# Reordering VectorE's routing work, the value unit, the paced fills and the tile widths in an attention and expert kernel

**Profiler page.** How to read it: one execution, slowest core, us unless ns; L and a number is a source line. 1 busy time by engine, 2 the same in 40 slices (tenths; PEclk the granted TensorE clock), 3 DMA queues, 4 the chain that set the end, 5 groups by cost and what they waited for, 6 DMA issues and landing times. The chain is left out here.

```text
span 1774.7 us, 40395 instructions
## 1 busy us (share of the span) xinstructions
PE 1731.3 (98%) x15462; PEld 1524.7 (86%) x15462; DVE 1215.7 (69%) x2807; ACT 932.3 (53%) x1652; POOL 180.4 (10%) x271
## 2 busy tenths in 40 slices
PE   9989999999999999999999999999999999999997
PEld 8878888888888888888888777877899999999996
DVE  6566777677677767776775456556677777777773
ACT  4645655555555556554654435445555555555551
POOL 1111110111011001101100010000000101001000
PEclk9999999999999999999999999999999999999999
DMA  7992222222132222222215289998666666776661
GB/s 258 381 317 72 80 82 62 82 71 80 54 89 83 63 71 80 85 69 71 76 29 171 78 287 395 365 351 302 215 212 214 209 217 219 219 219 219 212 202 36
DMA packets 128189, 292.72 MB, mean 165 GB/s; under 512 B 19619, under 2 KB 42851, under 8 KB 128048
## 3 DMA queue, kind: packets, MB, share of 16 engines
q1 hardware_dynamic: 104624, 225.46, 38.0%
q0 software_dynamic: 23424, 65.30, 12.4%
HBM read 244.04 MB, written 46.66 MB: 164 GB/s over the span
## 5 line engine op out<-in xcount | busy, mean ns | idle before, releaser
L1138 ACT ACTIVATE probs<-probs,neg_max 100x726 f32<-100x726 f32 x256 | 229.1, 896 | 199.9 <-DVE neg_max L1463 199.9
L1463 DVE CUSTOM_DVE_ANT_0 probs<-bank_rows,mask_sb 100x726 f32<-100x726 f32 x256 | 222.8, 908 | 27.0 <-PE bank_rows L779 21.0
L2542 DVE TENSOR_TENSOR w_low<-stage,w_high 128x1024 fp32r<-128x1024 f32 x176 | 213.4, 1223 | 36.4 <-ACT w_high L2446 35.9
L2446 ACT ACTIVATE w_high<-stage 128x1024 fp32r<-128x1024 f32 x176 | 183.8, 1057 | 34.5 <-DMA stage<-in_L_ffn_w 34.2
L2298 PE MATMUL bank_rows<-h_high,w_high 128*128 128x256 f32 x704 | 196.5, 279 | 0.0
L2298 PE MATMUL bank_rows<-h_low,w_high 128*128 128x256 f32 x704 | 196.5, 279 | 0.0
L2298 PE MATMUL bank_rows<-h_high,w_low 128*128 128x256 f32 x704 | 196.5, 279 | 0.0
L2469 ACT ACTIVATE gelu<-bank_rows,biases 128x256 f32<-128x256 f32 x176 | 82.4, 475 | 215.3 <-PE bank_rows L2298 182.3
L791 PEld LDWEIGHTS bank_rows<-ident,probs 100*120 100x120 f32 (+1 forms) x1536 | 155.8, 157 | 35.7 <-ACT probs L1138 26.1
L791 PE MATMUL bank_rows<-ident,probs 100*120 100x100 f32 (+1 forms) x1536 | 166.4, 258 | 18.2 <-ACT probs L1138 18.1
L1144 ACT ACTIVATE p_t<-bank_rows 121x1200 f32<-121x1200 f32 x128 | 149.0, 1164 | 60.5 <-PE bank_rows L791 60.4
(11 more groups left out here) (245 smaller groups left out, 3876.7 us busy)
## 6 DMA issues: line engine op xcount, KB each, us to landing
stage<-in_L_ffn_w SPq DMA_DIRECT2D x240, 512.0 KB, 4.5
plain_w<-in_L_ffn_w SPq DMA_DIRECT2D x15, 2048.0 KB, 12.2
expert_in_rows<-filling POOLq DMA_DIRECT2D x8, 3341.0 KB, 22.0
router_rows<-in_gate_rows POOLq DMA_DIRECT2D x112, 200.0 KB, 3.6
ctx_raw<-in_ctx SPq DMA_DIRECT2D x16, 720.0 KB, 4.7
ctx_raw<-in_ctx SPq DMA_DIRECT2D x15, 724.0 KB, 4.5
xs_sb<-expert_in_rows SPq DMA_DIRECT2D x11, 514.0 KB, 5.1
b_sb<-in_L_ffn_b SPq DMA_DIRECT2D x19, 256.0 KB
```

The source lines that it names most:

```text
L1138: nc.scalar.activation(p, p, ACT.Exp, bias=neg_max[:, h:h + 1], scale=-1.0, accum_out=exp_sum[:, h:h + 1]).then_inc(probs_ready, 1)
L1463: nc.vector.tensor_tensor_reduce(out=pieces(probs[:, q, :]), in0=slots_of(q)[0:S, :, 0:PIECE], in1=pieces(mask_sb[:]), scale=-1.0, scalar= ...
L2446: nc.scalar.activation(hi, src, ACT.Copy).then_inc(chunk_hi[which], 1)
L2542: nc.vector.tensor_tensor(lo, src, hi.bitcast(F32), ALU.subtract).then_inc(chunk_lo[which], 1)
```

**Timings so far.**

| | before |
|---|---|
| median of 3 runs | 1777.09 us |
| profiled execution, its own time | 1776.47 us |
| its span | 1774.7 us |
| TensorE busy | 1731.3 us (98%) |
| VectorE busy | 1215.7 us (69%) |
| ScalarE busy | 932.3 us (53%) |
| GpSimd busy | 180.4 us (10%) |
| mean busy share of the DMA engines, 85 to 100 us | 0.96 |

**Task.**

```python
x = x + tanh(g_xattn) * attn(layernorm(x), ctx, mask)          # softmax(q k^T * scale + mask) v, then Wo
x2 = layernorm(x)
gates = softmax(x2 @ gate_w + gate_b)                          # 8 experts
vals, idx = top_k(gates, 2)
h = gelu(gelu(x2 @ w1 + b1) @ w2 + b2) @ w3 + b3               # for each expert
x = x + tanh(g_ffn) * sum(vals * h[idx])
```

**Modification.** The order of several pieces of work on VectorE, ScalarE and TensorE changes; the amount of arithmetic does not. VectorE takes the norm of the input two batches ahead and the output norm in stage 0 rather than stage 1, and "choose" behind the scores of stage 3 rather than ahead of them. In even bodies the value unit V2 and the pair count go ahead of the queries. The fills are released at other counts of scored heads: five in batch 0, three after the first scores of batch 1, which wait for batch 1's mask. The first two tiles of context columns are 122 and 120 wide rather than 121 and 121. In the last body the early expert's products are grouped differently around the transposes, and in the expert blocks GpSimd's waits before the indirect additions move.

```diff
@@ -22,7 +22,7 @@
 PAIRS = 2
 HQ = P // HD
 NT = 6
-TT = 121
+TT = 122
 EVEN = T // 2 + T // 2 % 2
 HALVES = [(0, EVEN), (EVEN, T - EVEN)]
 PIECES, PIECE, PIECE_STEP, SLOT = 3, 242, 240, 256
@@ -30,7 +30,7 @@
 TP = PIECES * PIECE
 assert PIECE_STEP * (PIECES - 1) + PIECE == T
 PIECE_ORDER = ((2, 0, 1), (1, 2, 0))
-TILES = [(0, 121), (121, 121), (242, 120), (362, 120), (482, 120), (602, 120)]
+TILES = [(0, 122), (122, 120), (242, 120), (362, 120), (482, 120), (602, 120)]
 SCALE = float(HD) ** -0.5
 EPS = 1e-5
 E, HID = 8, 1024
@@ -53,6 +53,7 @@
 TPB = BLOCK // P
 BIG = float(np.finfo(np.float32).max)
 NEVER = -BIG
+FILL_AFTER = (1, 3, 5, 7, 9, H + 1, H + 3, H + 5)
 
 
 PRODUCTS = ((0, 0), (0, 1), (1, 0))
@@ -206,7 +207,7 @@
 EVEN_BODY = ("A3", "V3", "Y", "V4", "V5",
              "A0", "K31", "V0", "K00", "K10",
              "A1", "K20", "V1", "XT", "K01", "K11",
-             "A2", "K30", "Q01", "CNT", "V2", "K21")
+             "A2", "K30", "V2", "CNT", "Q01", "K21")
 ODD_BODY = ("A3", "V3", "Y", "V4", "V5",
             "A0", "K31", "Q23", "V0", "K00",
             "A1", "K20", "V1", "XT", "K10", "K01",
@@ -536,8 +537,8 @@
                            ).then_inc(router_loaded[k], 16)
 
         for e in range(E):
-            pool.wait_ge(scored, 11 * e // 4 + 1)
-            if e == E - 1:
+            pool.wait_ge(scored, FILL_AFTER[e])
+            if FILL_AFTER[e] == H + 1:
                 for k in range(ROUTER_SLOTS):
                     load_router(k)
             pool.dma_start(xs_dram[e * REGION:(e + 1) * REGION, :].rearrange("(t p) d -> p t d", p=P),
@@ -969,17 +970,14 @@
             attend(b, b, odd, 2)
             keys(b, n, 3, 0)
             transpose_probs(b, 6)
+            values(b, 2)
+            transpose_probs(b, 7)
+            count_pairs(b, t)
             if odd:
-                values(b, 2)
-                transpose_probs(b, 7)
-                count_pairs(b, t)
                 keys(b, n, 1, 1)
             else:
                 name = "Q01" if b < B - 2 else "Q"
                 queries(b, name, QUERY_TILES[name])
-                transpose_probs(b, 7)
-                count_pairs(b, t)
-                values(b, 2)
             keys(b, n, 2, 1)
 
         def last_body(b, odd):
@@ -1023,13 +1021,13 @@
 
             scores(b, 3)
             attend(b, b, odd, 2)
+            early_first(6, FRONT)
+            early_first(6, BACK)
+            transpose_probs(b, 6)
             router_logits(b, t)
-            early_first(6, FRONT)
-            transpose_probs(b, 6)
-            early_first(6, BACK)
             early_first(7, FRONT)
+            early_first(7, BACK)
             transpose_probs(b, 7)
-            early_first(7, BACK)
             count_pairs(b, t)
             project_o(b + 1, range(0, DT - 1))
             pe.wait_ge(early.raw, HT // 2)
@@ -1225,6 +1223,8 @@
             exps(b, 2)
             exps(b, 3)
             copy_probs(b, 0)
+            if b + 2 < B:
+                rstd_start(0, b + 2)
             copy_probs(b, 1)
             rstd_start(1, t)
 
@@ -1241,16 +1241,12 @@
                 ctx_high(n, 2)
                 copy_probs(b, 3)
                 ctx_high(n, 3)
-                if b + 2 < B:
-                    rstd_start(0, b + 2)
                 second_copy(t)
                 keys_high(b, n, 0, 0)
             else:
                 ctx_high(n, 2)
                 ctx_high(n, 3)
                 copy_probs(b, 3)
-                if b + 2 < B:
-                    rstd_start(0, b + 2)
                 second_copy(t)
                 keys_high(b, n, 0, 0)
                 keys_high(b, n, 1, 0)
@@ -1276,12 +1272,11 @@
             exps(b, 14)
             exps(b, 15)
             copy_probs(b, 6)
+            copy_probs(b, 7)
             if odd:
-                copy_probs(b, 7)
                 keys_high(b, n, 1, 1)
             else:
                 queries_high(b, "Q01" if b < B - 2 else "Q")
-                copy_probs(b, 7)
             keys_high(b, n, 2, 1)
 
         def last_body(b):
@@ -1741,58 +1736,53 @@
             ctx_low(n, 0)
             ctx_low(n, 1)
             recips(b, 0)
+            if b + 2 < B:
+                norm_in(b + 2)
             residual(b, t)
             residual_add(b, t)
             values_out(b, odd, 4)
+            norm_out(t)
             values_out(b, odd, 5)
 
             scored_around(b, 1, b, b, 0)
             keys_low(b, b, 3, 1)
-            norm_out(t)
+            dots(t, (0,))
             if b + 2 < B:
-                norm_in(b + 2)
+                ln_apply(0, b + 2, x_ln[:], xn[:], xn_ready)
+            recips(b, 1)
             if odd:
                 queries_low(b, "Q23")
-                recips(b, 1)
                 ctx_low(n, 2)
                 ctx_low(n, 3)
-                dots(t, (0,))
-                if b + 2 < B:
-                    ln_apply(0, b + 2, x_ln[:], xn[:], xn_ready)
+                dots(t, (1,))
                 values_out(b, 1 - odd, 0)
-                dots(t, (1, 2))
+                dots(t, (2,))
                 keys_low(b, n, 0, 0)
             else:
-                recips(b, 1)
                 values_out(b, 1 - odd, 0)
                 ctx_low(n, 2)
                 ctx_low(n, 3)
-                dots(t, (0,))
-                if b + 2 < B:
-                    ln_apply(0, b + 2, x_ln[:], xn[:], xn_ready)
+                dots(t, (1,))
                 keys_low(b, n, 0, 0)
-                dots(t, (1, 2))
+                dots(t, (2,))
                 keys_low(b, n, 1, 0)
 
             scored_around(b, 2, b, b, 1)
             keys_low(b, n, 2, 0)
+            dots(t, (3, 4))
             recips(b, 2)
-            dots(t, (3, 4))
             values_out(b, 1 - odd, 1)
             dots(t, (5, 6, 7))
             biased(t)
             less_max(t)
             keys_low(b, n, *((1, 0) if odd else (0, 1)))
-            choose(t)
             keys_low(b, n, 0 if odd else 1, 1)
 
             scored_around(b, 3, b, b, 2)
             keys_low(b, n, 3, 0)
+            choose(t)
             recips(b, 3)
-            if odd:
-                values_out(b, 1 - odd, 2)
-            else:
-                queries_low(b, "Q01" if b < B - 2 else "Q")
+            values_out(b, 1 - odd, 2)
             place(b, t)
             carry(t)
             aim(t)
@@ -1801,7 +1791,7 @@
             if odd:
                 keys_low(b, n, 1, 1)
             else:
-                values_out(b, 1 - odd, 2)
+                queries_low(b, "Q01" if b < B - 2 else "Q")
             keys_low(b, n, 2, 1)
 
         def last_body(b):
@@ -1835,9 +1825,9 @@
             scored_around(b, 3, b, b, 2)
             logits_out(b, t)
             logits_less_max(b, t)
+            early_raw(3)
             recips(b, 3)
             choose(t)
-            early_raw(3)
             place(b, t)
             carry(t)
             aim(t)
@@ -2169,6 +2159,7 @@
         with sp.Fori(0, NBIG - 1) as n:
             loads(n, True)
         loads(NBIG - 1, False)
+        sp.wait_ge(rows_added, 16 * (NSMALL + TPB * NBIG))
 
     def on_gpsimd(pool):
         def go():
@@ -2191,13 +2182,14 @@
 
         def add_rows(n):
 
+            pool.wait_ge(carried_step, 2 * n + 2)
+            go()
+            pool.wait_ge(rows_added, 16 * (NSMALL + TPB * n))
+            go()
             for t in range(TPB):
-                pool.wait_ge(carried_step, 2 * n + 2)
-                go()
                 pool.wait_ge(y_weighed, NSMALL + TPB * n + t + 1)
-
-                pool.wait_ge(rows_added, 16 * (NSMALL + TPB * n))
-                go()
+                if not isinstance(n, int):
+                    go()
                 nc.gpsimd.indirect_dma_start(
                     out=out, out_offset=bass.IndirectOffsetOnAxis(ap=number[:, t:t + 1], axis=0),
                     in_=y_sb[:, t, :], in_offset=None, compute_op=ALU.add).then_inc(rows_added, 16)
@@ -2249,7 +2241,6 @@
             add_rows(n)
             take_carried(n + 1)
         add_rows(NBIG - 1)
-        pool.wait_ge(rows_added, 16 * (NSMALL + TPB * NBIG))
 
     first_bank, second_bank, turned_bank, small_xt_bank = banks[0:2], banks[2:4], banks[4:6], banks[6]
 
```

**Predicted.** TensorE, busy 98% of the span, was taken as the bound. Gains of 5 + 6.5 + 2.5 + 0.3, about 14 us, were cut to 13 as waits shift, giving 1764 us, 1757 to 1772 in 8 of 10 cases.

**After the run.** New time over old: 0.9829, so faster.

The changed kernel takes 1746.62 us (median; 1745.7 to 1748.23) against 1777.09 us before: ratio 0.9829, 95% interval 0.9812 to 0.9846, 30.5 us less. The forecast was 1764 us, within 1757 to 1772.

A forecast was written before the change was run, and what follows sets the result against it.

The forecast's parts named there:

- these 43 us: Whole span: TensorE, busy 98%, can win back only its own standstills, about 43 us in all.
- 13.6 us of waits for probabilities: Transposes' 23 short waits outside batch 1's mask wait, many in late stages where VectorE begins the scores late.
- half, 6 to 7 us: Gain expected from the transposes' waits with "choose" behind stage 3's scores and the norms in stage 0.
- the 14 us counted: Sum of expected gains: 5 (fills), 6.5 (probabilities), 2.5 (bank and query waits), 0.3 (end); 13 taken.
- The tile widths should cost nothing: Context column tiles: shifting the widths by one column adds no work to TensorE and costs nothing.
- I count 5 of these 6.2 us: Batch 1's late mask: 4.49 us transpose wait plus 1.7 us low clock; the new fill release wins 5 us.
- strongest way to the other side: Late last fill delays gate rows and VectorE's dot products before batch 1's scores; stage 0 norms delay probabilities' copies: about 1781 us.
- The bank waits: Value unit's wait for queries' low part (2.9 us) and keys' for the bank (2.1 us) mostly go; 2.5 us gained.
- The end: End of the kernel: may give 0.3 us.

**Why the prediction was wrong.**

**The direction and TensorE as the bound were right; the size was not.** The forecast was 13 us less than before, the measurement 30.5 us less.

**Main cause: VectorE begins the scores in time, worth 16.8 us, mostly in stage 3, and 6.0 us, in stage 2 of the odd bodies.** TensorE's scores open each of the four stages of a batch's attention body, VectorE masks them, and "choose" is VectorE's choice of two experts for each row. Before, VectorE reached stage 3's scores 2.83 us behind TensorE (batch 10), since three things stood in line ahead of them: a wait of 1.05 us for exponents, one of 1.16 us for gate rows, and 2.1 us of "choose". The change takes out all three, and VectorE is 1.46 us behind. With "choose" alone put back the last stage began 4.7 us later (1753.74 us), with the dot products alone at their old places 0.1 us later (1747.65 us), and with both 16.8 us later (1764.69 us): 12 us of the price appear only when both are undone, as each move leaves slack for most of the other. With the norms put back into stage 1, in that stage's old order, the kernel took 1753.75 us and each odd stage 2 from batch 3 on took 1.11 us more, 6 x 1.11 = 6.7 us (6.0 us at the last stage, as batch 1 and some other stages came out some tenths shorter).

**The step that failed first: only TensorE's recorded standstills counted as something to win.** The prediction held that these 43 us are all there is, took 13.6 us of waits for probabilities, counted on half, 6 to 7 us, and named only "choose" and the norms as the cause. The price is the lateness of VectorE's first score. In stage 3 of batch 10 the transposes came 5.84 us into the stage, now 4.54: 1.30 us lost, while 0.30 us (for a bank) and 0.60 us (for probabilities) were recorded as waits before them. The rest was recorded as busy, since idle time counts from the recorded end of the matmul ahead and an undelayed one starts before that end. The Trainium skill, Perfetto Trace Analysis, section "Tensor Engine Instruction (MATMUL, LD_WEIGHTS)", says that the end of a TensorE instruction in the profile is computed and not observed. The trace is in line with it: 0.90 us recorded, 1.30 us lost. Over the whole span the standstills fell by 13.8 us, close to the 14 us counted, and TensorE's busy time by another 15.8 us, which the prediction put at nothing. With "choose" and the dot products both put back the busy time rose by 8.0 us, with the old tile widths by 10.6 us; the two do not simply add. That the standstills met the count is luck, as the terms behind it did not: the fills, counted at 5 us, gave a loss, and the end gave 2.9 us for the 0.3 counted.

**The dot products' move was not priced at all.** The prediction looked for idle time of TensorE and never at VectorE's own waits in stage 2, though they were in the trace before: between 140 and 900 us, 9.9 us for exponents ahead of the reciprocals and 12.5 us for gate rows.

**"The tile widths should cost nothing" was wrong.** With the old widths of 121 and 121 columns alone put back the kernel took 1753.15 us, and the last stage began 5.6 us later. The forms were in the trace before: weight loads of 121 columns took 184 ns on average, those of 120 took 142. The Trainium skill, TensorE: Matmul & The Clock Gate, section "LDWEIGHTS (loading the stationary operand)", has the time go with the number of columns over 1.2, an estimate of 100 to 102 ns for 120 to 122. The trace differs: 137 to 142 ns for 120 and 122, 184 for 121, and the measurement decides.

**"I count 5 of these 6.2 us" for the fills had the sign wrong.** The mask wait did shrink, from 5.53 to 2.21 us, and against the old pacing stages 0 and 1 of batch 1 are 5.1 and 1.3 us shorter, where the prediction counted 5. But what the prediction gave as its strongest way to the other side also happened: the last fill, released later, held back the gate rows, VectorE stood for 8.23 us and TensorE for 6.71, and stage 2 of batch 1 is 9.5 us longer. With the old pacing alone put back the last stage began 3.7 us earlier (1743.76 us): in the bodies the new pacing costs 3.7 us.

**The bank waits went about as predicted, by another way.** The prediction took 5.0 us of them and let half reappear elsewhere. The waits for the queries' low part (2.9 us) and for the keys' bank (2.1 us) are gone, and 2.3 us stand in 13 new waits for the value units' bank. With choose and the dot products both put back, a keys' wait of 3.2 us returned while the value unit stayed ahead of the queries, so it hung on VectorE's lateness. What the unit's place is worth by itself wasn't isolated: with both moves undone the even stage 3 is 15.92 us against 16.37 before, which leaves 7 x 0.45 = 3.2 us for it and for all else that differs.

**The end gave 2.9 us and not 0.3.** The last matmul starts 12.0 us before the end of the span before and 9.0 us after. GpSimd's last addition follows VectorE's last result sooner, here before:

```profile
1763.22 0.75 DVE L2573 SCALAR_TENSOR_TENSOR y_sb<-bank_rows,weight,weighed_b 128x512 f32<-128x512 f32 x1 [4.85 <-DMA out<-y_sb,number]
1764.80 1.55 POOL L2201 DMA_INDIRECT out<-y_sb,number  x1 [4.04 <-DMA out<-y_sb,number]
```

and after:

```profile
1736.55 0.75 DVE L2564 SCALAR_TENSOR_TENSOR y_sb<-bank_rows,weight,weighed_b 128x512 f32<-128x512 f32 x1 [4.85 <-DMA out<-y_sb,number]
1737.58 1.55 POOL L2193 DMA_INDIRECT out<-y_sb,number  x1 [4.04 <-DVE y_sb L2564]
```

The issue comes 1764.80 - 1763.97 = 0.83 us after the result before and 1737.58 - 1737.30 = 0.28 us after it now. The other 2.4 us lie behind the issue, where the diff moves the last wait from GpSimd to SyncE; that this wait is the reason was not tried.

**The sum.** Undone in four steps, choose and dot products as a pair (16.8), norms (6.0) and widths (5.6) less the pacing (3.7) make 24.7 of the 25.9 us in the bodies. The rest isn't separated, and the parts need not add exactly: with the pair undone, stage 3 of the odd bodies takes 15.09 us against 14.86 before. The value unit's place, the regrouped products of the last body and the moved waits of the expert blocks were not undone by themselves.

**What to carry to other kernels.**

Where engines work in program order, price a move by how late the first instruction of the next critical group starts, compared with stages where it starts in time, and count the in-order waits ahead of it as well as the work. Where a stage has a later wait, as here for the value unit's bank, part of the saving goes into that. Two moves can look worth 4.7 and 0.1 us when undone alone and be worth 16.8 us together, so undo them together too. Compare the shapes of one instruction in the trace before calling a change of width free, and follow a transfer that is delayed to whatever waits for all of its kind.

**What the runs showed of the hardware.**

A stationary block of 100 partitions and 121 columns of f32 took TensorE 184 ns on average to load in the transposes, while 120 columns took 137 to 142 ns and 122 columns 138 ns. The value units, with blocks of 128 partitions, showed no such gap before (182 to 183 ns for 121 columns, 181 to 185 for 120). Other odd widths were not tried.

TensorE's granted clock was 0.67 in 6 us of its 6.7 us standstill and 0.55 in the 7 us after, so mostly its lower level there, 1.2 GHz of 2.4; from 146 to 150 us it was 1.00. The stage with that standstill took 23.40 us, against 13.94 with the old pacing: 9.46 us more for a standstill of 6.71 us.
